# A graph-attention and quantized-FFN layer: out-of-table indices for nodes without an edge, and 47 instead of 36 edge tiles gathered ahead

**Profile.** The page is one execution under the profiler, slowest core; times in us unless marked ns, Lnnn a source line. Parts: engine busy times, 40 slices in busy tenths (PEclk is TensorE's granted clock), DMA queues, the critical chain, the costliest instruction groups (busy, mean ns, idle before and its releaser), DMA issues. The chain is left out here.

```text
span 683.4 us, 11520 instructions
## 1 busy us (share of the span) xinstructions
PE 548.1 (80%) x2848; PEld 402.4 (59%) x2848; DVE 549.6 (80%) x1504; ACT 437.3 (64%) x1016; POOL 418.8 (61%) x393
## 2 busy tenths in 40 slices
PE   5899999478998998979988989305788777777786
PEld 3567676357777777858877867203455445444453
DVE  7889899768869788869978878526898888888896
ACT  2488788447555565636755653008788888888884
POOL 5823264577777777777777770037766666666640
PEclk8799999699999999989999999755555555555555
DMA  8788886203344332554333532528999999999992
GB/s 229 245 294 305 302 292 211 82 4 98 106 161 130 118 112 97 166 165 160 115 113 97 176 120 88 208 53 118 263 300 298 296 296 304 301 299 298 297 250 95
DMA packets 54738, 130.89 MB, mean 192 GB/s; under 512 B 15582, under 2 KB 15582, under 8 KB 52280
## 3 DMA queue, kind: packets, MB, share of 16 engines
q1 hardware_dynamic: 31432, 86.64, 35.4%
q0 software_dynamic: 23280, 43.99, 29.5%
HBM read 87.41 MB, written 43.54 MB: 192 GB/s over the span
## 5 line engine op out<-in xcount | busy, mean ns | idle before, releaser
L935 PE MATMUL bank_pair<-Whi,xThi 128*128 128x512 f32 x320 | 134.2, 419 | 21.3 <-DVE vbuf L1266 21.3
L936 PE MATMUL bank_pair<-Wlo,xThi 128*128 128x512 f32 x320 | 127.3, 398 | 0.0
L576 POOL DMA_INDIRECT ssrc<-src_table,gather_i x80 | 86.7, 1083 | 30.3 <-issue 21.6
L581 POOL DMA_INDIRECT sdst<-dst_table,gather_i x80 | 87.0, 1087 | 24.4 <-issue 23.8
L739 ACT ACTIVATE xThi<-bank_pair 128x512 fp32r<-128x512 f32 x80 | 47.7, 596 | 78.8 <-PE bank_pair L917 78.8
L939 PE MATMUL bank_pair<-Whi,xTlo 128*128 128x512 f32 x320 | 87.1, 394 | 0.0
L935 PEld LDWEIGHTS bank_pair<-Whi,xThi 128*128 128x128 f32 x320 | 61.2, 191 | 34.5 <-issue 19.4
L939 PEld LDWEIGHTS bank_pair<-Whi,xTlo 128*128 128x128 f32 x320 | 60.7, 190 | 14.1
L936 PEld LDWEIGHTS bank_pair<-Wlo,xThi 128*128 128x128 f32 x320 | 61.3, 192 | 10.9
L1202 DVE TENSOR_TENSOR xTlo<-bank_pair,xThi 128x512 fp32r<-128x512 f32 x80 | 54.6, 682 | 8.7 <-ACT xThi L739 8.6
L1006 PE MATMUL bank_pair<-identF,vbuf 128*128 128x128 f32 x160 | 39.3, 427 | 27.7 <-ACT vbuf L814 27.4
(11 more groups left out here) (271 smaller groups left out, 1327.7 us busy)
## 6 DMA issues: line engine op xcount, KB each, us to landing
x_in<-in_x SPq DMA_DIRECT2D x54, 512.0 KB, 5.6
edge_rows<-row SPq DMA_DIRECT2D x19, 1064.0 KB, 4.1
out<-prod SPq DMA_DIRECT2D x39, 512.0 KB, 8.3
xg<-in_x SPq DMA_DIRECT2D x15, 512.0 KB, 11.4
row<-in_x SPq DMA_DIRECT2D x9, 512.0 KB, 11.6
ssrc<-src_table,gather_i POOLq DMA_INDIRECT x80
sdst<-dst_table,gather_i POOLq DMA_INDIRECT x80
wide<-in_L_gnn_Ws SPq DMA_DIRECT2D x4, 256.0 KB, 7.2
```

The costliest lines, as they stand in the source:

```text
L576: gp.indirect_dma_start(ssrc[:, G % TB, r, :], None, src_table, bass.IndirectOffsetOnAxis(ap=gather_i[:, G, 1, r:r + 1], axis=0), bounds_c ...
L581: gp.indirect_dma_start(sdst[:, G % TB, r, :], None, dst_table, bass.IndirectOffsetOnAxis(ap=gather_i[:, G, 0, r:r + 1], axis=0), bounds_c ...
L935: pe.matmul(ps[:], hi, Whi[:, c, :], start=(c == 0), stop=False)
L936: pe.matmul(ps[:], hi, Wlo[:, c, :], start=False, stop=False)
```

**Timings so far.**

| | before |
|---|---|
| median of three runs | 684.38 us |
| profiled execution | 685.43 us, span 683.4 us |
| TensorE matmul busy | 548.1 us (80%) |
| VectorE busy | 549.6 us (80%) |
| ScalarE busy | 437.3 us (64%) |
| GpSimd busy | 418.8 us (61%) |
| DMA | 130.89 MB, mean 192 GB/s |

**Task.**

```python
def gnn(x, src, dst, Ws, Wb, a_w, a_b):            # x is layernormed
    for h in range(8):
        Wx = x @ Ws[h] + Wb[h]
        s = leaky_relu(Wx[dst] @ a_w[h, :64] + Wx[src] @ a_w[h, 64:] + a_b[h], 0.2)
        alpha = segment_softmax(s, dst, n)
        outs.append(segment_sum(alpha[:, None] * Wx[src], dst, n))   # zero for a node without an edge
    return stack(outs, 1).reshape(n, 512)

def ffn(x, w_up, w_down):                          # ternary weights, int8 activations
    h = round_clamp(relu(bitlinear(x, w_up)))      # 512 -> 64
    return bitlinear(h, w_down)                    # 64 -> 512

x = x + gnn(layernorm(x), ...)
x = x + ffn(layernorm(x), ...)
```

**Patch.** Two things are done. First, a node without an edge gets the index 20,000, which lies behind the table, and the accumulating gather leaves its row of x as it is; the 128 zero rows and their fill are gone. Second, the list of buffers for x tiles gathered ahead grows: seven tiles go into `vbuf`, `carry` and three quarters of `row`, 32 into 32 recurring slots (28 before), eight into the x buffers of the projection stage as before. That makes 47 tiles ahead of the edge stage's own gathers and leaves 33 to it (44 before), at 11 in six groups and not 22 in nine. The first tiles of the fold wait until the x tiles in `vbuf` and `carry` have been read. The diff, without the removed declarations and the constants that they needed:

```diff
@@ -93,15 +93,17 @@
     FS = 4
-    XS = 28
+    XO = 7
+    XS = 32
     XI = 8
     TB = 4
-    XA = XS + XI
+    XA = XO + XS + XI
+    MORE = 6
     NB = FULL + TN
     NG1 = NT // GR
     assert EP * ET == E and H * DH == D and C * P == D and FULL == NT - 2
-    rows = nc.dram_tensor("edge_rows", (P * ET + P, RW), F32, kind="Internal").ap()
+    rows = nc.dram_tensor("edge_rows", (P * ET, RW), F32, kind="Internal").ap()
     dst_table = nc.dram_tensor("dst_table", (N, H), F32, kind="Internal").ap()
...
@@ -189,7 +189,7 @@
         xg = sb("xg", [P, 2, GR, D])
-        xg_more = sb("xg_more", [P, 4, D])
+        xg_more = sb("xg_more", [P, MORE, D])
         sdst = sb("sdst", [P, TB, GR, H])
...
@@ -389,29 +388,47 @@
-            j = t if t < XS else t - XS if t < XA else (t - XA) % XS
-            return j, 16 * (1 + sum(u % XS == j for u in range(XS, min(t, XA - 1) + 1)) + sum((u - XA) % XS == j for u in range(XA, t + 1)))
+            if t < XO:
+                return XS - XO + t, 32
+            if t < XO + XS:
+                return t - XO, 16
+            if t < XA:
+                return t - XO - XS, 32
+            j = (t - XA) % XS
+            return j, 16 * (1 + (t - XA) // XS + 1 + (j < XI or j >= XS - XO))
+
+        def flat(ap, i):
+
+            return ap[:, i * D:(i + 1) * D]
         def x_slot(t):
-            if XS <= t < XA:
-                return x_in[:, (t - XS) // 2, t % 2, :]
-            i = t if t < XS else (t - XA) % XS
-            if i < 8:
-                return xg[:, i // GR, i % GR, :]
-            if i < 12:
+            if t < XO:
+                return (vbuf[:, 0, :], carry[:, 0, :], vbuf[:, 1, :], carry[:, 1, :], row[:, 1, 0, 0:D], row[:, 1, 1, 0:D], row[:, 1, 2, 0:D])[t]
+            if XO + XS <= t < XA:
+                return x_in[:, (t - XO - XS) // 2, (t - XO - XS) % 2, :]
+            i = t - XO if t < XO + XS else (t - XA) % XS
+            if i == 0:
+                return xg_more[:, 0, :]
+            if i < 9:
+                return xg[:, (i - 1) // GR, (i - 1) % GR, :]
+            if i < 14:
                 return xg_more[:, i - 8, :]
-            if i < 16:
-                return prod[:, i - 12, :, :].rearrange("p h d -> p (h d)")
+            if i == 14:
+                return qT[:].rearrange("p k d -> p (k d)").bitcast(F32)
+            if i == 15:
+                return hq[:].rearrange("p a k f -> p (a k f)")
+            if i < 18:
+                return flat(mB[:].rearrange("p h q -> p (h q)"), i - 16)
             if i < 20:
-                return Wsb[:, i - 16, :, :].rearrange("p h d -> p (h d)")
-            if i < 22:
-                return awb[:].rearrange("p h d -> p (h d)")[:, (i - 20) * D:(i - 19) * D]
+                return (tailrow, fixrow)[i - 18][:, 0:D]
             if i < 24:
-                return (wbb[:], zrow[:, 0:D])[i - 22]
-            if i < 26:
-                return mB[:].rearrange("p h q -> p (h q)")[:, (i - 24) * D:(i - 23) * D]
-            return (tailrow, fixrow)[i - 26][:, 0:D]
+                return prod[:, i - 20, :, :].rearrange("p h d -> p (h d)")
+            if i < 28:
+                return Wsb[:, i - 24, :, :].rearrange("p h d -> p (h d)")
+            if i < 30:
+                return flat(awb[:].rearrange("p h d -> p (h d)"), i - 28)
+            return (wbb[:], zrow[:, 0:D])[i - 30]
...
@@ -557,8 +572,6 @@
-            gp.wait_ge(pads_set, 6)
-            gp.dma_start(rows[P * ET:P * ET + P, :], zrow[:]).then_inc(fill_out, 16)
...
@@ -584,8 +597,8 @@
             gp.sem_inc(pool_gate, 1)
-            for t in range(GR):
-                gather_x(t)
+            for i in range(GR):
+                gather_x(XO + 1 + i)
...
@@ -597,26 +610,29 @@
             gp.wait_ge(wts_ready, 1)
-            gp.wait_ge(fill_out, 16)
             gp.wait_ge(prod2_ready, C)
-            early = (8, 9, 10, 11, 12, 13, 14, 15, 4, 5, 6, 7, 20, 21, 22, 23, 24, 25, 26, 27)
-            for n, t in enumerate(early):
-                gp.wait_ge(lo1_done, 8 + 5 * n // 2)
+            early = (0, *range(9, 24), 28, 29, 30, 31, 5, 6, 7, 8)
+            for n, i in enumerate(early):
+                gp.wait_ge(lo1_done, 8 + 2 * n)
                 gp.sem_inc(pool_gate, 1)
-                gather_x(t)
+                gather_x(XO + i)
             gp.wait_ge(Whi_ready, C)
             gp.tensor_tensor(Wlo[:], Wsb[:].rearrange("p c h d -> p c (h d)"), Whi[:].bitcast(F32), ALU.subtract).then_inc(Wlo_ready, 1)
             gp.wait_ge(Wlo_ready, 1)
-            gp.sem_inc(pool_gate, 1)
-            for t in range(16, 20):
-                gather_x(t)
+            gp.wait_ge(shifted, C)
+            for n in range(GR + XO):
+                gp.wait_ge(lo1_done, 8 + 2 * (len(early) + n))
+                if n >= GR:
+                    gp.wait_ge(x_got2[x_sem(n - GR)[0]], 16)
+                gp.sem_inc(pool_gate, 1)
+                gather_x(XO + 24 + n if n < GR else n - GR)
             for j in range(XI):
                 gp.wait_ge(lo1_done, NT - XI + j + 1)
                 if j % GR == GR - 1:
                     gp.wait_ge(sq1_done, NT - XI + j + 1)
                 gp.wait_ge(x_got2[j], 16)
                 gp.sem_inc(pool_gate, 1)
-                gather_x(XS + j)
+                gather_x(XO + XS + j)
...
@@ -637,13 +653,13 @@
                 gather_dst(G, b)
-                for t in range(XA + 22 * (G - 2) // 9, XA + 22 * (G - 1) // 9):
-                    gp.wait_ge(normed, t - (XS if t >= XA + XS else XA) + 1)
-                    if x_sem(t)[1] > 32:
-                        gp.wait_ge(x_got2[x_sem(t)[0]], x_sem(t)[1] - 16)
+                for t in range(XA + 11 * (G - 2) // 6, XA + 11 * (G - 1) // 6):
+                    gp.wait_ge(normed, t - (XS if t >= XA + XS else XA - XO) + 1)
+                    gp.wait_ge(x_got2[x_sem(t)[0]], x_sem(t)[1] - 16)
                     gp.sem_inc(pool_gate, 1)
                     gather_x(t)
+            gp.wait_ge(normed, XA + 20)
             ch.link(gp.memset(fixrow[:], 0.0))
...
@@ -669,7 +685,7 @@
                     gp.indirect_dma_start(y_pair(a)[:, k, :], None, rows, bass.IndirectOffsetOnAxis(ap=where, axis=0),
-                                          compute_op=ALU.add, bounds_check=lim_rows, oob_is_err=True).then_inc(rg_got[q % FS], 16)
+                                          compute_op=ALU.add, bounds_check=lim_rows, oob_is_err=False).then_inc(rg_got[q % FS], 16)
...
@@ -1088,7 +1104,7 @@
             ch.mark(ve.tensor_tensor(fold2[:], identF[0:4 * H, 0:2 * H], identF[0:4 * H, 2 * H:4 * H], ALU.add))
-            ch.mark(ve.memset(last_end[:], P * ET))
+            ch.mark(ve.memset(last_end[:], FAR))
...
@@ -1260,6 +1274,8 @@
                     ch.need(fold.mark)
+                if isinstance(t, int) and t < 2:
+                    ve.wait_ge(normed, 2 * t + 2)
                 ch.mark(ve.tensor_tensor(heads(carry[:, r % 2, :]), heads(prev), over(wc[:, b, 1, :, r + 1], DH), ALU.mult))
...
@@ -1308,7 +1324,7 @@
                 ve.wait_ge(off_done, 1)
-                mark = ch.mark(ve.tensor_tensor(off[:], off_ps, zero_row[:, 1:2], ALU.subtract))
+                mark = ch.mark(ve.tensor_scalar(off[:], off_ps, float(FAR + 1), None, ALU.subtract))
                 yield
...
@@ -1317,7 +1333,7 @@
                 ch.need(mark)
-                ve.tensor_scalar(last_sb[:], counted[:], zero_row[:, 0:1], None, ALU.add).then_inc(last_ready, 1)
+                ve.tensor_scalar(last_sb[:], counted[:], float(FAR), None, ALU.add).then_inc(last_ready, 1)
                 yield
...
```

More of the change, by code:

```diff
@@ L160, in build @@
         counted = sb("counted", [P, NB])
-        zero_row = sb("zero_row", [P, 2])
         off = sb("off", [P, 1])
@@ L168, in build @@
         fix_idx = sb("fix_idx", [P, 1], I32)
-        zero_i = sb("zero_i", [P, 1], I32)
         last_sb = sb("last_sb", [P, NB], I32)
@@ L262, in build @@
         consts_set = sem("consts_set")
-        fill_out = sem("fill_out")
         x_got1 = [sem(f"x_got1_{i}") for i in range(QS)]
@@ L450, in _ @@
                 load(2 * q, q, x_got1)
-            sp.wait_ge(pads_set, 6)
+            sp.wait_ge(pads_set, 4)
             dst2 = dst.rearrange("(p t) -> p t", t=ET)
@@ L539, in _ @@
             lim_nodes = gp.to_reg(N - 1)
-            lim_rows = gp.to_reg(P * ET + P - 1)
+            lim_rows = gp.to_reg(P * ET - 1)
             gp.memset(dst_i[:], FAR).then_inc(pads_set, 1)
@@ L545, in _ @@
             gp.memset(src_i[:], 0).then_inc(pads_set, 1)
-            gp.iota(zero_i[:], [[0, 1]], base=P * ET, channel_multiplier=1).then_inc(pads_set, 1)
-            gp.memset(zrow[:], 0.0).then_inc(pads_set, 1)
             gp.iota(edge_no[:], [[1, ET]], base=0, channel_multiplier=ET).then_inc(consts_set, 1)
@@ L1165, in _ @@
             ch.mark(ve.memset(ones, 1.0))
-            ch.mark(ve.tensor_copy(zero_row[:, 0:1], zero_i[:]))
             ch.link(ve.tensor_scalar(neg_a[:], dst_f[:], 0.5, 1.0 / FULL, ALU.add, ALU.mult))
```

(1 more changed line is left out.)

**After the run.** The edit saved 3.8% of the run time.

The changed kernel takes 661.90 us (median of four runs, 657.40 to 665.52), the kernel before in the same comparison 685.62 us. The ratio is 0.9624 with a 95% interval of 0.9579 to 0.9669. The profiled execution of the changed kernel took 665.52 us, at the upper end of the four, with a span of 663.6 us.

What follows compares the result with a forecast made beforehand. The prediction took GpSimd's gather queue to bound the edge stage and the DMA engines the FFN stage. 684.4 - 11 (edge and projection) - 19 (FFN) = 654 us, range 643 to 668 us.

Steps and rivals of the forecast that it cites:

- 19 us forecast: FFN stage: skipping rows of nodes without an edge takes 0.5 us less over some 37 pairs, 19 us off.
- VectorE is the next limit: FFN stage: once the DMA bound falls to about 4.2 us, VectorE, busy 35.2 of 40 us, bounds.
- limit of 4.54 us: FFN stage: the time a pair at which VectorE would bound; 4.65 us a pair was expected.
- the DMA share was to fall from 108 points to 87: FFN stage: skipping about 37% of the nodes' rows takes 21 points of 108 off the DMA engines.
- 15 us of gathers: Edge stage: eleven x gathers at 1.37 us each leave GpSimd's queue, which bounds the stage.
- 3 us of waits: Edge stage: 3 us taken off the gain for new waits at the first folds and group 10's store.
- The two waits that the prediction named: Edge stage: first folds wait on buffers still holding x; group 10's store waits behind x loads; 3 us taken off.
- the 12 us forecast: Edge stage: the gain left from 15 us of freed gathers less 3 us for new waits.
- 1 us forecast: Projection stage: takes 2.9 MB more with DMA engines at 0.81 and TensorE at 79.5 of 85 us; about 1 us.
- net: 11 us off: Edge and projection stages together: 15 us of gathers, less 3 us of waits and about 1 us of projection.
- the 30 us forecast: Whole kernel: 11 us off edge and projection stages plus 19 us off the FFN stage, 684.4 to 654 us.

**Why the prediction was right.**

The change made the kernel faster, 685.62 to 661.90 us, for two separate reasons. Skipping the rows of nodes without an edge shortened the FFN stage from 232 to 213 us; issuing 11 gathers fewer shortened the edge stage from 323 to 312 us. With the out-of-table index alone the kernel took 667.94 us and with the longer list of tiles gathered ahead alone 676.79 us, against 686.39 us for the kernel before in that comparison. About 7 us were lost again ahead of the edge stage. Forecast were 654 us, 643 to 668 us.

**FFN stage: 19 us forecast, 19 us measured.** The prediction held that the DMA engines bound this stage, that 37% of the gathered rows are skipped and that VectorE is the next limit, so that a pair takes 4.65 us and not 5.16. In every trace in which all rows are moved the stage took 231.6 to 232.6 us, in every one in which 37% are skipped 213.0 to 213.4 us. VectorE runs one reduction `up` for each of the 40 pairs; its first and last start, before and after:

```profile
L1446 DVE TENSOR_REDUCE up<-wide x40: 1203/1211/1221, 462.9 to 668.9; 128x2 f32<-128x1026 f32 x40
```

```profile
L1462 DVE TENSOR_REDUCE up<-wide x40: 1204/1212/1222, 460.6 to 648.9; 128x2 f32<-128x1026 f32 x40
```

A pair took 5.28 us in the mean before and 4.83 us after, and 5.31 and 4.74 us between 500 and 640 us. The prediction counted 31 pairs in 160 us, so its 5.16 us a pair and its limit of 4.54 us came out low; the step that it forecast, 0.5 us a pair, was 0.57 us.

That it is the skipped traffic, and not the 128 shared zero rows, is shown by a kernel that gathered as many rows as before from spread places: 686.34 us, no change. That the transfers do not bind any longer is shown by skipping the other 63% too: the stage fell by only another 2.5 us, to 210.8 us, with the DMA share at 0.70 and the same 4.8 us a pair. What binds in their place is not settled. In the changed kernel's trace VectorE is busy for 39.3 to 39.4 us of 40 from 540 to 620 us, but GpSimd's own loop, a small operation and two gathers a pair, is nearly as long. In the kernel before, when the stage began and VectorE was busy for only 8.7 of 20 us, GpSimd started the first gather of a pair every 4.6 us (start, length; then the stretch from 455 to 475 us, with the busy times of PE, PE's weight loads, DVE, ACT, POOL):

```profile
454.57 1.65 POOL x_in L671
459.20 1.59 POOL x_in L671
463.75 1.60 POOL x_in L671
```

```profile
455.00:475.00 20.00, 6.74 (x36) 4.66 (x36) 8.66 (x23) 10.99 (x28) 15.03 (x13) 0.50 0.77 109
```

The prediction put VectorE first and GpSimd close behind; no run separates the two. One figure on the way was off: the DMA share was to fall from 108 points to 87, and it read 105 at the new pace; per pair the packets took 13% less time and not 19%, (58.2% + 45.0%) x 140 us / 30 pairs = 4.8 us against (56.3% + 51.5%) x 160 us / 31 = 5.6 us. It cost little, since removing the rest of that traffic was worth 2.5 us.

**Edge stage: 15 us of gathers less 3 us of waits forecast, 11.5 us measured.** GpSimd's queue of gathers bounded the stage, and 11 of them left it. The stage was 321.9 to 325.0 us with 36 tiles ahead and 311.3 to 312.6 us with 47. The queue was the cause and not the 2.9 MB of x: 11 gathers of 4 KB each, put back in place of those of 256 KB, made the stage 329.7 us long; 3.0 us of that is a wait of their own. The two waits that the prediction named do not show in the changed kernel's trace, at the first folds or at the store of group 10. In their place GpSimd stood for 5.1 us in group 2, where the first x gather of the stage waits for its slot. That the 12 us forecast came so close to 11.5 us is in part luck: the 3 us taken off were for waits that did not come, and the wait that came was not foreseen.

**Ahead of the edge stage: 1 us forecast, about 7 us measured.** This is the step that was mis-sized. "The projection stage takes 2.9 MB more ... about 1 us" covered one of three costs. The projection stage grew from 101.7 to 103.5 us in the mean of three traces with 36 tiles ahead and five with 47; the three with 36 tiles alone lie up to 5.4 us apart, so this term is barely resolved, and the changed kernel's trace beside that of before (104.9 against 99.1 us) overstated it. The first gather from the table came 5.0 us after the table's store, not 3.4 (means). With 47 tiles ahead GpSimd issues its last x gather 0.2 to 1.2 us after the store, with 36 it did so 3.7 us ahead of it, and the store landed in 2.9 to 4.2 us in the five traces with 47 tiles and in 2.3 to 2.5 us in the three with 36 (changed kernel, DMA issues, 125 to 141 us):

```profile
src_table<-src_tab SPq DMA_DIRECT2D x1, 390.0 KB, 4.2
dst_table<-dst_tab SPq DMA_DIRECT2D x1, 312.0 KB, 4.4
x_in<-in_x,gather_i POOLq DMA_INDIRECT x7, 3.8
```

And the setup ended at 27.7 us, not 24.2, which was not foreseen at all: without the fill of the zero rows the weights landed about 1 us earlier, GpSimd multiplied them while VectorE did its index operations, and these took 1.1 to 1.3 us each and not 0.2. The setup was late in all four traces without the fill whose products were not held, and early in all three with it; with GpSimd's products held back until VectorE was done it ended at 25.3 us. The time of that kernel, 661.00 us, was not distinguishably better.

So the prediction's "net: 11 us off" for the edge and projection stages was 11.5 - 6.9 = 4.6 us, and the whole change fell about 6 us short of the 30 us forecast. The sum from the means of the stages, -19.0 - 11.5 + 1.8 + 1.6 + 3.5 = -23.6 us, lies at the 23.7 us between the medians; with single traces that differ by 5 us in one stage, so close an agreement is chance.

**What to carry to other kernels.**

A stage's gain can be read off as far as its second limit: the busy time of the next engine in the same stretch (35.2 us of 40 at 5.31 us a pair, so 4.67 us) lay within 2% of the new period (4.74 us). Two engines can have limits of the same size, here VectorE and GpSimd's loop of 4.6 us, and then a further gain has to lighten both. A queue of gathers is priced by their number, not by their bytes, when its engine spends 1.3 us on the issue of each. Removing a transfer or moving work into an earlier stage also moves the order of that stage, so cut both traces at the same events and look at the stages that were not meant to change; and take a stage's cost from several traces before a few us are put down to anything.

**What the runs showed of the hardware that was not expected.**

A skipped row is nearly free for the DMA engines but not for GpSimd. With all rows skipped, 8,640 packets took 3.3% of 16 engines in 140 us, 0.033 x 16 x 140 / 8,640 = 8.6 ns each; with all rows moved, 8,658 packets took 56.3% in 160 us, 166 ns each. GpSimd issued its two gathers a pair all the same.

A DMA share near or above 1 does not say that the DMA engines are the limit. The FFN stage reads 1.05 to 1.06 in the changed kernel, hardly less than 1.08 before, and yet with that load cut to 0.70 it became only 1% shorter. The chain of waits and the time to landing (8.4 us against 5.2 us for a store) told the two cases apart.

VectorE operations of 0.2 us took 1.08 to 1.32 us while GpSimd worked through products of two tiles in SBUF, and GpSimd's four products took 7.0 us when VectorE multiplied beside them and 4.9 us when it started first. The Trainium skill, "SBUF — State Buffer", section "Who interferes with whom", has it that the two engines share a pair of ports, that a VectorE operation with two inputs in SBUF or a copy in a two-port mode and a GpSimd operation that reads SBUF exclude each other for a whole instruction, and that the order of issue decides who blocks. The traces here agree: each small operation that ran beside the products lasted about as long as one of them, 1.23 us.
